# Two depthwise taps of six tiles on TensorE as diagonal products, v turned in chunks between products, eight token buffers in the layernorm

## What was changed

The accumulator of six tiles (5, 6, 7, 9, 10, 11) begins with two taps, the centre and its left neighbour, formed on TensorE from `raw` with diagonal weights that GpSimd builds; ScalarE copies that sum with the bias into `acc`, and VectorE adds seven taps instead of eight. In these tiles all eight raw copies come first. A v tile is turned and copied chunk by chunk between the products of the tile two places later. The layernorm has eight token buffers instead of five, which lie in the third accumulator, so the angle computation first waits for the last turning; the position load moves with the buffer count. Weights are loaded three tiles ahead instead of two.

```diff
     VT = CC
-    X_SLOTS, W_SLOTS_, ACCS = 5, 3, 3
+    X_SLOTS, W_SLOTS_, ACCS = 8, 3, 3
...
     FIRST_PART, SECOND_PART = (VT, VT + CC), (VT + 1, VT + CC + 1)
+    MID = TAPS // 2
+    ON_PE = (MID, MID - 1)
+    PE_TILES = (5, 6, 7, 9, 10, 11)
+    by_pe = lambda i: i in PE_TILES
+    taps_of = lambda i: [t for t in range(TAPS) if t not in (ON_PE if by_pe(i) else (MID,))]
+    steps_upto = lambda i: sum(len(taps_of(j)) - 1 for j in range(i))
...
         xn = sb("xn", [P, CC, N])
-        xr = [sb(f"xr{s}", [P, C]) for s in range(X_SLOTS)]
...
         whole = flat[ACCS - 1]
+        xr = [whole[:, s * C:(s + 1) * C] for s in range(X_SLOTS)]
+        diag = [sb(f"diag{s}", [P, len(ON_PE), P]) for s in range(2)]
...
         rot_step, rotated, v_turned, v_copied = [sem(n) for n in ("rot_step", "rotated", "v_turned", "v_copied")]
+        diag_set, taps_done = sem("diag_set"), sem("taps_done")
...
                 load_weights(1)
+                load_weights(2)
                 for i in range(TILES):
-                    if i + 2 < TILES:
-                        load_weights(i + 2)
+                    if i + W_SLOTS_ < TILES:
+                        load_weights(i + W_SLOTS_)
...
                         pe.wait_ge(ln_copied, 4 * (n + 1))
-                    wait(pe, centre_done, NCH * i + n - 3)
+                    m = NCH * i + n - 4
+                    wait(pe, raw_done if by_pe(m // NCH) else centre_done, m + 1)
...
-                def turn_values(g):
-                    pe.wait_ge(conv_done, g + 1)
-                    for n in range(NCH):
-                        wait(pe, v_copied, NCH * g + n - 1)
-                        for b in range(4):
-                            at = n * CH + b * P
-                            last = nc.tensor.transpose(ps_v[n % 2][:, b * P:(b + 1) * P], flat[g % ACCS][:, at:at + P], ident)
-                        last.then_inc(v_turned, 1)
+                def turn_values(g, n):
+                    if n == 0:
+                        pe.wait_ge(conv_done, g + 1)
+                    wait(pe, v_copied, NCH * g + n - 1)
+                    for b in range(4):
+                        at = n * CH + b * P
+                        last = nc.tensor.transpose(ps_v[n % 2][:, b * P:(b + 1) * P], flat[g % ACCS][:, at:at + P], ident)
+                    last.then_inc(v_turned, 1)
+                def two_taps(i, n):
+                    k = PE_TILES.index(i)
+                    if n == 0:
+                        pe.wait_ge(diag_set, len(ON_PE) * (k + 1))
+                    pe.wait_ge(raw_done, NCH * i + n + 1)
+                    wait(pe, centre_done, NCH * i + n - 1)
+                    for m, t in enumerate(ON_PE):
+                        last = nc.tensor.matmul(ps_l[n % 2][:, :].rearrange("p (r c) -> p r c", c=IMG), diag[k % 2][:, m, :],
+                                                raw[i % 2][:, 1 + n * rows:1 + (n + 1) * rows, t % 3:t % 3 + IMG], start=m == 0, stop=m == len(ON_PE) - 1)
+                    last.then_inc(taps_done, 1)
...
                         product(i, n)
-                    if i - 1 < VT:
-                        turn_values(i - 1)
+                        if 0 <= i - 2 < VT:
+                            turn_values(i - 2, n)
+                    if by_pe(i):
+                        for n in range(NCH):
+                            two_taps(i, n)
...
+                def acc_free(i):
+                    if i >= ACCS:
+                        if i - ACCS < VT:
+                            act.wait_ge(v_turned, NCH * (i - ACCS + 1))
+                        else:
+                            act.wait_ge(out[i % ACCS], stores_upto(i - ACCS))
                 def copy_raw(i, n):
-                    mid = TAPS // 2
...
                         wait(act, conv_done, i - 1)
-                        if i >= ACCS:
-                            if i - ACCS < VT:
-                                act.wait_ge(v_turned, NCH * (i - ACCS + 1))
-                            else:
-                                act.wait_ge(out[i % ACCS], stores_upto(i - ACCS))
+                        if not by_pe(i):
+                            acc_free(i)
...
                                          ps_q[n % 4][:, :].rearrange("p (r c) -> p r c", c=IMG), ACT.Copy).then_inc(raw_done, 1)
-                    nc.scalar.activation(flat[i % ACCS][:, n * CH:(n + 1) * CH], ps_q[n % 4][:, :], ACT.Identity,
-                                         bias=tp[:, i, TAPS:TAPS + 1], scale=tp[:, i, mid:mid + 1]).then_inc(centre_done, 1)
-                def copy_values(g):
+                def copy_centre(i, n):
+                    if n == 0 and by_pe(i):
+                        acc_free(i)
+                    at = slice(n * CH, (n + 1) * CH)
+                    if by_pe(i):
+                        act.wait_ge(taps_done, NCH * PE_TILES.index(i) + n + 1)
+                        nc.scalar.activation(flat[i % ACCS][:, at], ps_l[n % 2][:, :], ACT.Identity,
+                                             bias=tp[:, i, TAPS:TAPS + 1]).then_inc(centre_done, 1)
+                    else:
+                        nc.scalar.activation(flat[i % ACCS][:, at], ps_q[n % 4][:, :], ACT.Identity,
+                                             bias=tp[:, i, TAPS:TAPS + 1], scale=tp[:, i, MID:MID + 1]).then_inc(centre_done, 1)
+                def copy_values(g, n):
+                    piece, at = n * CH // PART, n * CH % PART
+                    s = piece % 2
+                    if at == 0:
+                        wait(act, v_out[s], V_STORES * (PARTS // 2 * g + piece // 2))
+                    act.wait_ge(v_turned, NCH * g + n + 1)
+                    nc.scalar.activation(tmp[:, s, at:at + CH], ps_v[n % 2][:, :], ACT.Copy).then_inc(v_copied, 1)
+                def copy_tile(i):
                     for n in range(NCH):
-                        piece, at = n * CH // PART, n * CH % PART
-                        s = piece % 2
-                        if at == 0:
-                            wait(act, v_out[s], V_STORES * (PARTS // 2 * g + piece // 2))
-                        act.wait_ge(v_turned, NCH * g + n + 1)
-                        nc.scalar.activation(tmp[:, s, at:at + CH], ps_v[n % 2][:, :], ACT.Copy).then_inc(v_copied, 1)
+                        copy_raw(i, n)
+                        if not by_pe(i):
+                            copy_centre(i, n)
+                        if 0 <= i - 2 < VT:
+                            copy_values(i - 2, n)
+                    if by_pe(i):
+                        for n in range(NCH):
+                            copy_centre(i, n)
...
                     copy_raw(0, n)
-                for n in range(NCH):
-                    copy_raw(1, n)
+                    copy_centre(0, n)
+                copy_tile(1)
...
                 nc.scalar.activation(sn[:, :], sn[:, :], ACT.Sin).then_inc(sines, 1)
-                copy_values(0)
                 for i in range(2, TILES):
-                    for n in range(NCH):
-                        copy_raw(i, n)
-                    if i - 1 < VT:
-                        copy_values(i - 1)
+                    copy_tile(i)
...
                     dve.wait_ge(pos_in, 32)
+                    dve.wait_ge(ln_turned, NT)
...
                     dve.wait_ge(centre_done, NCH * (i + 1))
-                    others = [t for t in range(TAPS) if t != TAPS // 2]
+                    others = taps_of(i)
...
                         if m > 0:
-                            dve.wait_ge(conv_step, (TAPS - 2) * i + m)
+                            dve.wait_ge(conv_step, steps_upto(i) + m)
...
                     nc.gpsimd.tensor_tensor(rstd[:, j:j + 1], var_eps[:, j:j + 1], power[:, :], ALU.pow).then_inc(rstd_done, 1)
+                pool.wait_ge(taps_in, 16)
+                for k, i in enumerate(PE_TILES):
+                    wait(pool, taps_done, NCH * (k - 1))
+                    for m, t in enumerate(ON_PE):
+                        nc.gpsimd.tensor_scalar(diag[k % 2][:, m, :], k_sb[:, K_ID:K_ID + P], tp[:, i, t:t + 1], None, ALU.mult).then_inc(diag_set, 1)
 def attention_and_routing(nc, x_tok, masks, w_out, b_out, router_w, router_b, q_d, k_d, v_win, x1_d, tn_d, ids_d,

```

## The program it belongs to

```python
x = x + conv_attention(_ln_c(x), ...)         # layernorm over 512 channels, 64x64 image
#   inside, in this order:
qkv = jnp.einsum('nchw,oc->nohw', hidden_states, w_qkv)            # 512 -> 1536 channels
qkv = jax.lax.conv_general_dilated(qkv, w_dw, (1, 1), 'SAME', ..., # 3x3, one filter a channel
        feature_group_count=qkv.shape[1]) + b_dw[None, :, None, None]
q, k = rotary(q), rotary(k)                   # first 32 of 64 channels of each head
out = neighbourhood_attention(q, k, v, 7x7)   # then the output projection
t = tokens(x)
t = t + moe_ffn(_ln_t(t))                     # router, top 6 of 64 experts, shared experts
```

## Where the time went without the edit

| | |
|---|---|
| time, median of 3 | 2836.02 us |
| profiled execution | 2836.41 us, span 2834.6 us |
| mean granted TensorE clock | 0.931 |
| busy over the span | PE 2422.5 us, DVE 1536.7 us, ACT 816.6 us, POOL 1349.2 us |
| first and last start of a tap operation (L343) | 113.0 us, 644.2 us |
| first load of the attention stage | 660.17 us |

### Profiler output for the unedited kernel

The page is one execution under the profiler, slowest core; times in us unless marked ns, Lnnn a source line. Parts: engine busy times, 40 slices in busy tenths (PEclk is TensorE's granted clock), DMA queues, the critical chain, the costliest instruction groups (busy, mean ns, idle before and its releaser), DMA issues. The chain is left out here.

```text
span 2834.6 us, 33986 instructions
## 1 busy us (share of the span) xinstructions
PE 2422.5 (85%) x7915; PEld 1274.7 (45%) x7916; DVE 1536.7 (54%) x2730; ACT 816.6 (29%) x1966; POOL 1349.2 (48%) x1428
## 2 busy tenths in 40 slices
PE   5668839244999999838999999999999999799999
PEld 3334314113777777523444444444444444344444
DVE  5988999984477777743222222222222222256675
ACT  2323313113755665301222222222222222211110
POOL 3000000000155555567666777667767666376554
PEclk8889969676999999959999999999999999999999
DMA  4044232046455543217875544565456655277665
GB/s 147 19 88 86 50 78 56 0 92 198 138 133 164 156 145 102 66 68 239 288 269 166 166 142 164 186 230 185 142 167 209 204 182 167 81 237 242 206 205 164
DMA packets 189040, 427.04 MB, mean 151 GB/s; under 512 B 38931, under 2 KB 68883, under 8 KB 179220
## 3 DMA queue, kind: packets, MB, share of 16 engines
q1 hardware_dynamic: 108436, 261.65, 30.5%
q0 software_dynamic: 49408, 107.66, 13.0%
q10 hardware_dynamic: 31104, 56.64, 5.3%
HBM read 301.39 MB, written 124.42 MB: 150 GB/s over the span
## 5 line engine op out<-in xcount | busy, mean ns | idle before, releaser
L1018 POOL DMA_INDIRECT xg<-tn_d,quarter x864 | 817.5, 946 | 352.4 <-issue 252.7
L1051 PE MATMUL ps_u<-w,xT 128*128 x1728 | 784.9, 597 | 28.8 <-DVE xT L1157 28.4
L1162 DVE TENSOR_TENSOR h<-sg,ps_u 128x256 f32<-128x256 f32 x216 | 91.0, 421 | 808.3 <-ACT sg L1105 808.3
L1051 PEld LDWEIGHTS ps_u<-w,xT 128*128 128x128 f32 x1728 | 312.9, 191 | 346.8 <-issue 346.2
L343 DVE SCALAR_TENSOR_TENSOR acc<-raw,tp,acc 128x4096 f32<-128x4096 f32 x96 | 430.3, 4485 | 48.9 <-ACT acc L274 45.5
L232 PE MATMUL ps_q<-xn,wt 128*128 128x512 f32 x768 | 351.3, 620 | 118.9 <-DMA wt<-in_w_qkv 112.7
L1069 PE MATMUL ps_y<-w,hT 128*128 x864 | 406.1, 592 | 1.5 <-ACT hT L1100 1.5
L849 POOL TENSOR_TENSOR xt<-xt,bo_all 128x512 f32<-128x512 f32 x32 | 41.3, 1290 | 613.9 <-DMA ids_d<-zeros 613.6
L232 PEld LDWEIGHTS ps_q<-xn,wt 128*128 128x128 f32 x768 | 153.2, 202 | 310.1 <-issue 188.4
L1253 POOL DMA_INDIRECT got<-rows_d,place x192 | 209.9, 1093 | 152.1 <-DVE o L1352 59.7
L1157 DVE STREAM_TRANSPOSE xT<-xg 128x512 f32<-128x512 f32 x216 | 238.9, 1106 | 44.9 <-DMA xg<-tn_d,quarter 27.1
(11 more groups left out here) (182 smaller groups left out, 2672.0 us busy)
## 6 DMA issues: line engine op xcount, KB each, us to landing
w<-in_experts SPq DMA_DIRECT2D x64, 1536.0 KB
rows_d<-y ACTq DMA_DIRECT2D x216, 256.0 KB
v<-v_win SPq DMA_DIRECT2D x64, 392.0 KB
v_win<-tmp SPq DMA_DIRECT2D x256, 56.0 KB
k<-k_d SPq DMA_DIRECT2D x8, 1792.0 KB, 12.3
xg<-tn_d,quarter POOLq DMA_INDIRECT x864
rows_d<-zero SPq DMA_DIRECT2D x10, 1024.0 KB, 12.1
xr<-in_x_tok SPq DMA_DIRECT2D x32, 256.0 KB, 2.8
```

Of the source, the lines that this page charges most:

```text
L1018: nc.gpsimd.indirect_dma_start(out=xg[s][:, f, :], out_offset=None, in_=tn_d.rearrange("n (q c) -> (n q) c", q=QS), in_offset=bass.Indirec ...
L1051: last = nc.tensor.matmul(ps_u[s % 2][:, :], xT[s % 2][:, c * P:(c + 1) * P], w[:, bass.ds(slot, 1), c * 2 * F:(c + 1) * 2 * F].rearrange( ...
```

## Expected

VectorE was taken to set the pace from 113 us to 648 us. Fewer taps 26.9 + idle time 45.5 - new gap 9 - cold starts 4 + layernorm 15 = 74 us, so 2762 us; range 2745 to 2786.

## Timing with the edit

The edit saved 2.8% of the run time.

The changed kernel takes 2757.64 us (median of 4 runs, 2754.23 to 2760.99) beside 2836.44 us before: ratio 0.9719, 95% interval 0.9692 to 0.9746, 79 us shorter. The profiled execution took 2760.99 us, its span is 2759.1 us, its mean granted clock 0.955 (0.931 before).

A forecast was written before the change was run, and what follows sets the result against it.

The forecast's parts named there:

- Fewer taps: On VectorE, each of six tiles saves one tap operation, 6 x 4.485 = 26.9 us.
- The gaps of the v tiles: Ahead of tiles, values turned one tile later between products no longer delay preparation; part of the 45.5 us idle time closed.
- A tile's preparation: On TensorE, an interleaved tile needs about 31 us after its raw buffer comes free, under the 35.9 us of a convolution.
- The gaps behind the rotations: Weights of tile 7 no longer queue behind stores, which held TensorE for 52.65 us and cost VectorE 10.07 us.
- The new gap ahead of tile 5: Tile 5 has diagonals behind its preparation, 45 us against a convolution of 35.9 us, leaving about 9 us idle.
- TensorE against VectorE in the tiles with diagonals: Tiles 6 to 11 need 41 us each on TensorE against 31.4 us on VectorE; two rotations of 29 us just absorb it.
- The allowance of 4 us for cold starts: In the tile stage, another 4 us lost to cold starts, taken off the gain besides the tile 5 gap.
- the strongest counter-case: TensorE stays at the lower clock, diagonal tiles take 82 us, ending about 180 us later, near 3010 us; slower: 0.02.
- The layernorm: VectorE waits 28.6 us for tokens; eight buffers let it run ahead until TensorE limits, a gain of 15 us.

## Review

### Why the prediction was right, and which terms were off

The forecast was 2762 us, a gain of 74 us, made of fewer taps, closed gaps and a shorter layernorm, less a new gap and an allowance. The kernel took 2757.64 us, 79 us less. The main cause is that VectorE, which sets the pace of the stage with operations of 4.49 us, stands still for 8.05 us in front of tiles instead of 45.5 us (37.5 us), has six such operations fewer (27.1 us), and starts on them 14.4 us earlier; these three make up 79.0 us, the whole shortening of the stage.

Fewer taps: six operations, 26.9 us forecast, 27.1 us measured. The operation kept its length (4485 and 4487 ns) with TensorE reading the same image. With the diagonal products left out and all else kept the kernel took 2779.83 us and the taps ended 19.9 us later: the six operations come back and the new gap goes.

The gaps of the v tiles: it was forecast that turning v by chunks, one tile later, takes it out of the way. With the turning put back whole and one tile earlier, gaps of 8.65, 5.78, 5.32 and 19.95 us returned and the kernel took 2790.0 us. What the forecast did not name is why the whole turning was long: in it ScalarE waited 54.3 us in eight pieces for parts of `tmp` to be stored, and TensorE behind it; in the changed kernel this wait is gone. A tile's preparation was forecast at 31 us and measured 28.7 us: convolution 1 freed its image at 170.80 us, and the last copy of tile 3 ended at 198.68 + 0.77 = 199.45 us. A chunk with its turning took 3.87 us, not 3.4 + 0.75 = 4.15 us, because a turning adds only 0.43 us from start to start.

The gaps behind the rotations: it was forecast that early weights close them. With the weights of tiles 7 to 11 loaded late again, 26.87 and 27.18 us of idle time returned and the kernel took 2814.07 us. The outcome was right, the wording was not: the weights did not wait behind stores under way, but behind their issue. The transfer queue in the kernel before:

```profile
307.99 0.38 SPq L166 DMA_DIRECT2D wt<-in_w_qkv  x1
384.42 9.35 SPq L189 DMA_DIRECT2D q_d<-acc  x8
393.82 1.21 SPq L166 DMA_DIRECT2D wt<-in_w_qkv  x1
```

From 308.4 to 384.42 us the queue issues nothing; its next instruction waits for the end of the rotation, and the weights stand behind it in program order until 393.82 us. TensorE starts 4.9 us behind that issue. In the changed kernel the weights of tile 7 are issued ahead of that store and of the rotation:

```profile
280.04 0.38 SPq L174 DMA_DIRECT2D wt<-in_w_qkv  x1
```

The store is issued from 347.03 us on.

The Trainium skill, "DMA: Bandwidth & Descriptors", section "Anatomy of one DMA — SWDGE (gpsimd) path", says that a semaphore wait takes place on the issuing sequencer before dispatch and not in the DMA engines. The trace agrees for this queue, which issued nothing for 76.0 us.

The new gap ahead of tile 5: forecast 9 us, measured 8.05 us, and partly by luck. The chunks with their turnings were priced 2 us too long (4.15 us for 3.87 us), and the forecast of the gap left out the restart at the lower clock, 5.29 - 3.60 = 1.7 us, which stands in it; the two nearly cancel. With tile 5 given back its eighth tap on VectorE the gap vanished, the stage was 3.5 us shorter and the kernel took 2754.56 us.

TensorE against VectorE in the tiles with diagonals: 41 us a tile was forecast, and in the changed kernel the products of tile 6 begin at 285.95 us and those of tile 7 at 327.16 us, 41.2 us. That the two rotations absorb this held: no gap came at tiles 6 to 11.

The allowance of 4 us for cold starts, taken beside the gap, is the term that was wrong. TensorE did restart at the lower clock, but ahead of one tile only did VectorE wait for it, the 1.7 us that the 8.05 us of tile 5 already hold. The engines of two stretches of the changed kernel (stretch, its length, busy us by engine, granted clock, DMA share, GB/s):

```profile
142.00:184.00 42.00, 38.88 (x121) 19.02 (x120) 41.71 (x10) 17.46 (x31) 0.00 (x0) 1.00 0.64 114
...
352.00:394.00 42.00, 39.35 (x93) 17.16 (x91) 41.71 (x10) 13.47 (x21) 7.71 (x2) 1.00 0.65 150
```

The clock granted was 1.00 in both, where the kernel before had 0.76 from 142 to 184 us and 0.50 from 352 to 394 us, when TensorE stood idle for the weights. From 226 to 268 us, with the restart ahead of tile 5, it was 0.96. After a pause of 4.84 us, at 206.87 us, a chunk took 4.70 us for 3.60 us and cost nothing: tile 4 was ready at 236.24 + 0.77 = 237.01 us, 5.9 us before VectorE began it. The Trainium skill, "TensorE: Matmul & The Clock Gate", section "Part 1: The HAM clock gate (the "warmup" mystery)", names the two levels, 1.2 and 2.4 GHz, and idleness as what lowers it; the granted clocks of these stretches agree, 0.50 where TensorE did nothing for 42 us. So the strongest counter-case, a TensorE at the lower level through the tiles with diagonals, did not come about: with more work and early weights it had fewer pauses. From 352 to 394 us the granted clock was 0.84 with the diagonals left out and 0.82 with late weights.

The layernorm: 15 us forecast, 14.4 us measured. The 15 us were not worked out from parts, so that they came so close is luck. VectorE ends its part 20.6 us earlier (59.23 + 1.61 = 60.84 us for 81.45 us), and gives 6.15 us back to the new wait for the last turning. The timeline at that place in the changed kernel:

```profile
60.22 3.60 PE L242 MATMUL ps_q<-xn,wt 128*128 128x512 f32 x8
...
65.75 1.11 PE L231 MATMUL ps_l<-k_sb,acc 128*128 128x128 f32 x8 [1.06 <-ACT xn L285]
```

The last eight turnings stand behind a product chunk of 3.60 us in TensorE's program order, and the angles can't write into the buffers before them. With five buffers and the late position load the kernel took 2782.99 us and the layernorm was no shorter than before, so the buffers are the cause; moving the position load did nothing with five buffers. A part of the gain is TensorE's clock: the six product chunks between the turnings took 27.5 us in the kernel before (4.17 to 4.91 us each) and 23.6 us in the changed one (3.60 us each, and one of 5.55 us), the granted clock being 0.89 and 0.94 up to 60 us, 0.91 and 1.00 from 60 to 100 us.

### What to carry to other kernels

Work moved from the engine that sets the pace to one that prepares its input pays only while the preparation stays hidden: the diagonals were worth 20 us with the waits mended, and cost 20 us when they alone were added to the kernel before (2858.92 us against 2838.57 us). The parts are not independent: put back one at a time, they lengthened the stage by 19.9, 56.5, 34.4 and 21.4 us, 132 us against a gain of 79.0 us, for with the diagonals in place late weights leave gaps of 26.87 and 27.18 us instead of 10.07 and 8.96 us. Look first at what stands ahead of the preparation in the program order of each engine and of the transfer queue, here a load behind a store that waits for the slow engine, and a whole turning between two products, held up by the stores of its own buffer. Compare the chain of preparation with the operation that hides it for each tile by itself: of six tiles with the same change, one fell short, by 8.05 us.

### What the runs showed of the hardware

A diagonal product that reads a strided window of the padded image costs TensorE the same as a dense one: 32 instructions in 13.90 us, 0.43 us each, the pace of the qkv product.

GpSimd's time for one and the same diagonal depends on what VectorE does beside it. Its timeline in the changed kernel:

```profile
60.16 2.56 POOL L440 TENSOR_SCALAR diag<-k_sb,tp 128x128 f32<-128x128 f32 x4
286.21 1.18 POOL L440 TENSOR_SCALAR diag<-k_sb,tp 128x128 f32<-128x128 f32 x2 [223.49 <-PE ps_l L262]
...
371.51 7.71 POOL L440 TENSOR_SCALAR diag<-k_sb,tp 128x128 f32<-128x128 f32 x2 [40.67 <-PE ps_l L262]
```

Four diagonals took 2.56 us (0.64 us each) and two took 1.18 us (0.59 us each) while VectorE stood idle for most of the time; two took 7.71 us (3.9 us each) beside the tap operations, which read two arrays from SBUF. The Trainium skill, "GPSIMD Engine Reference", section "1. Specifications", states that GpSimd shares its SBUF interfaces with VectorE and contends with VectorE instructions that have two SBUF inputs; the trace agrees, with a factor of over six. The tap operation that ran wholly beside these diagonals, from 374.3 us, took its usual 4485 ns; the two that were running when a pair of diagonals ended, from 378.7 and 446.4 us, took 4592 and 4594 ns, 0.11 us more. It cost nothing here, since a diagonal is wanted only a tile later.
